# An attention layer: third parts on GpSimd, three PSUM banks for the projections, first scores amid the last group

**Trace summary.** One profiled execution on the slowest core, in us unless ns is written; L12 is line 12 of the kernel. 1 busy time (PEld: TensorE's weight loads), 2 busy tenths in 40 slices (PEclk: granted clock), 3 DMA queues, 4 the chain that ended last, 5 costly groups with the idle time before them and its releaser, 6 DMA issues. The chain is left out here.

```text
span 707.1 us, 17358 instructions
## 1 busy us (share of the span) xinstructions
PE 663.7 (94%) x5576; PEld 471.6 (67%) x5640; DVE 547.1 (77%) x1005; ACT 578.2 (82%) x825; POOL 558.8 (79%) x290
## 2 busy tenths in 40 slices
PE   3889899999999999999999999999999998899997
PEld 1444566666666666666666666666666667789897
DVE  6885878888888888888888888888888876576431
ACT  2678788998998999989999999989989986877550
POOL 2326989998989989998999999999899945283590
PEclk9899999999999999999999999999999999999999
DMA  7896698999888889988898898998988960000001
GB/s 246 294 353 218 213 372 279 292 317 297 304 297 296 292 299 291 304 298 294 303 306 295 291 313 280 301 313 304 306 284 294 298 192 1 1 0 32 30 1 60
DMA packets 68301, 172.58 MB, mean 244 GB/s; under 512 B 9265, under 2 KB 26161, under 8 KB 68273
## 3 DMA queue, kind: packets, MB, share of 16 engines
q1 hardware_dynamic: 66160, 164.86, 69.9%
q10 hardware_dynamic: 1152, 4.19, 1.6%
q0 software_dynamic: 960, 3.15, 1.3%
HBM read 161.69 MB, written 10.49 MB: 243 GB/s over the span
## 5 line engine op out<-in xcount | busy, mean ns | idle before, releaser
L677 POOL TENSOR_TENSOR ring<-ring,neg_mask 128x1024 f32<-128x1024 f32 x224 | 472.8, 2150 | 31.6 <-DMA ring<-in_bias 31.5
L716 DVE CUSTOM_DVE_ANT_0 ring<-banks,ring 128x1024 f32<-128x1024 f32 x256 | 312.4, 1221 | 69.7 <-issue 57.2
L758 ACT ACTIVATE ring<-ring,neg_max 128x1024 f32<-128x1024 f32 x256 | 294.9, 1152 | 37.2 <-DVE neg_max L716 30.1
L818 PEld LDWEIGHTS banks<-ident,ring 128*128 128x128 f32 x2048 | 236.1, 140 | 66.5 <-DVE big L734 16.1
L818 PE MATMUL banks<-ident,ring 128*128 128x128 f32 x2048 | 268.4, 274 | 4.3 <-DVE big L734 1.4
L779 ACT ACTIVATE big<-banks 128x512 f32<-128x512 f32 x320 | 182.1, 590 | 11.7 <-PE banks L818 11.7
L807 PE MATMUL banks<-k_st,q_st 128*128 128x512 bf16 x479 | 145.8, 380 | 7.6 <-issue 3.0
L831 PE MATMUL banks<-big,v_st 128*32 128x256 f32 x2048 | 136.4, 385 | 0.0
L734 DVE COPY big<-banks 128x512 f32<-128x512 f32 x192 | 131.1, 683 | 2.0 <-PE banks L818 2.0
L831 PEld LDWEIGHTS banks<-big,v_st 128*32 128x32 f32 x2048 | 53.7, 109 | 43.5 <-issue 21.0
L807 PEld LDWEIGHTS banks<-k_st,q_st 128*128 128x128 bf16 x512 | 42.4, 98 | 50.7 <-DVE neg_max L716 35.8
(11 more groups left out here) (127 smaller groups left out, 537.6 us busy)
## 6 DMA issues: line engine op xcount, KB each, us to landing
ring<-in_bias SPq DMA_DIRECT2D x248, 512.0 KB, 4.6
q_st<-q_parts SPq DMA_DIRECT2D x64, 96.0 KB, 3.9
ring<-in_bias ACTq DMA_DIRECT2D x8, 512.0 KB, 6.8
k_st<-k_parts SPq DMA_DIRECT2D x64, 64.0 KB, 3.7
k_st<-k_parts SPq DMA_DIRECT2D x32, 96.0 KB, 3.7
ctx_all<-in_x SPq DMA_DIRECT2D x2, 1024.0 KB, 9.4
big<-in_mask SPq DMA_DIRECT2D x2, 1024.0 KB, 14.3
w<-in_W POOLq DMA_DIRECT2D x2, 1024.0 KB, 7.0
```

The source lines that it names most:

```text
L677: pool.tensor_tensor(ring[:, t, :], ring[:, t, :], neg_mask[:, bass.ds(u // H, 1), t, :].rearrange("p o k -> p (o k)"), ALU.add).then_inc( ...
L716: nc.vector.tensor_tensor_reduce(out=ring[:, t, :], in0=banks[:, s:s + 2, :].rearrange("p b n -> p (b n)"), in1=ring[:, t, :], scale=-1.0, ...
L758: act.activation(ring[:, t, :], ring[:, t, :], ACT.Exp, scale=-1.0, bias=neg_max[:, parity, t:t + 1]).then_inc(probs_ready, 1)
L818: last = nc.tensor.transpose(banks[:, pt_bank(half, t), k * P:(k + 1) * P], ring[:, t, kt * P:(kt + 1) * P], ident[:, :])
```

**Timings so far.**

| what | value |
|---|---|
| time, median of three runs (range) | 709.53 us (709.01 to 709.6) |
| the profiled execution: its time, its span | 708.99 us, 707.1 us |
| busy in the span: PE, DVE, ACT, POOL | 663.7, 547.1, 578.2, 558.8 us |
| mask on GpSimd (L677), mean of 224 | 2150 ns |
| third part on VectorE (L498) at 34.86 us | 0.68 us |
| idle of GpSimd ahead of the 224 masks, in all | 31.6 us, most ended by DMA ring<-in_bias |
| first transposes of head 0 (L818) begin at | 77.98 us |

**Computes.**

```python
x = _ln(src) * (1.0 + scale) + shift          # scale and shift from the timestep
q = (x @ Wq + bq).reshape(B, S, N_HEAD, HEAD_DIM).transpose(0, 2, 1, 3)
k = (x @ Wk + bk)...; v = (x @ Wv + bv)...    # likewise
scores = einsum('bhqd,bhkd->bhqk', q / math.sqrt(HEAD_DIM), k) + attention_bias
scores = where(src_mask, -inf, scores)
probs = softmax(scores, axis=-1)
x = x + (einsum('bhqk,bhkd->bhqd', probs, v)... @ Wo + bo)
h = _ln(x) * g2 + beta2
return x + _gelu2(h @ W1 + b1) @ W2 + b2
```

**Change tried.**

- The third parts of batch 0 move from VectorE to GpSimd, so GpSimd takes all of them.
- GpSimd's order becomes: for groups 0 and 1 the sum with b_o and four third parts each; then the seven masks of head 0, with the sums and third parts of groups 2 and 3 between them.
- The projections go through three PSUM banks (2, 3, 6), not two (2, 3).
- Tile 0 of head 0 moves ahead: its scores come after the second of the last group's four projections on TensorE, its shift after the second residue on VectorE, its exponential after the third part-one on ScalarE. The last v projection comes before the scores of tile 1, not after.
- The store of x1 of a group comes before that group's own parts rather than one group ahead; in group 2 the loads of the first stacks come before it. VectorE's wait for the stores moves behind heads 0 and 1.

```diff
+QK_BANKS = (2, 3, 6)
...
@@ sync
-                if k + 1 < B * NG:
-                    store_x1(k + 1)
+                if 0 < k < NG:
+                    store_x1(k)
                 if k == NG:
...
                     load_stacks(sp, 0, 0)
+                    store_x1(NG)
                 if k == NG + 1:
                     load_stacks(sp, 1, 1)
+                    store_x1(NG + 1)
...
@@ scalar
-                    act.activation(qk_parts[k % 2][:, n, 0, :], banks[:, 2 + n % 2, :], ACT.Identity,
+                    act.activation(qk_parts[k % 2][:, n, 0, :], banks[:, QK_BANKS[(QK * k + n) % len(QK_BANKS)], :], ACT.Identity,
                                    bias=b_qk(n)).then_inc(part1_ready, 1)
...
                     convert_mask(MASKS_BESIDE * k + n, MASKS_BESIDE * k + n + 1)
+                    if k == B * NG - 1 and n == 2:
+                        exponentials(act, 0, 0, 0)
...
@@ vector
-            def third_part(k, n):
-
-                m = QK * k + n
-                dve.wait_ge(part2_ready, m + 1)
-                nc.vector.tensor_tensor(qk_parts[k % 2][:, n, 2, :], residue[m % RESIDUES],
-                                        qk_parts[k % 2][:, n, 1, :], ALU.subtract).then_inc(part3_ready[0], 1)
...
-                    if b == 0 and n > 0:
-                        third_part(k, n - 1)
                     if n < 2 and 0 < k < B * NG - 1:
                         (scale_x1, shift_x1)[n](k + 1)
-                if k + 1 < B * NG:
-                    save_v(dve, k)
-                if b == 0:
-                    third_part(k, QK - 1)
+                    if k == B * NG - 1 and n == 1:
+                        shift(dve, 0, 0, 0)
+                save_v(dve, k)
...
@@ tensor
                     last.then_inc(qk_ready, 1)
+                    if k == B * NG - 1 and n == 1:
+                        scores(pe, 0, 0, 0, 0)
                 if k + 1 < B * NG:
                     transpose_x1(k + 1)
-                    project_v(pe, k)
+                project_v(pe, k)
...
-            pe.wait_ge(xT_saved, DC + DC * NG * B)
-            scores(0, 0, 0, 0)
-            pe.wait_ge(residue_ready, 2 + QK * NG * B)
-            scores(0, 0, 1, 0)
-            project_v(pe, B * NG - 1)
+            pe.wait_ge(residue_ready, len(QK_BANKS) + QK * NG * B)
+            scores(pe, 0, 0, 1, 0)
...
@@ gpsimd
-            pool.wait_ge(mask_done, T)
-            for m in range(QK * NG, QK * NG * B):
-                k, n = divmod(m, QK)
+            def third_part(k, n):
+                m = QK * k + n
                 pool.wait_ge(part2_ready, m + 1)
                 pool.tensor_tensor(qk_parts[k % 2][:, n, 2, :], residue[m % RESIDUES],
-                                   qk_parts[k % 2][:, n, 1, :], ALU.subtract).then_inc(part3_ready[1], 1)
-                if m - QK * NG < len(POOL_MASKED):
-                    mask(0, POOL_MASKED[m - QK * NG])
+                                   qk_parts[k % 2][:, n, 1, :], ALU.subtract).then_inc(part3_ready[k // NG], 1)
+
+            for k in range(NG):
+                add_b_o(k)
+                for n in range(QK):
+                    third_part(k, n)
+            pool.wait_ge(mask_done, T)
+            mask(0, POOL_MASKED[0])
+            mask(0, POOL_MASKED[1])
+            add_b_o(2)
+            mask(0, POOL_MASKED[2])
+            third_part(2, 0)
+            third_part(2, 1)
+            mask(0, POOL_MASKED[3])
+            third_part(2, 2)
+            third_part(2, 3)
+            add_b_o(3)
+            mask(0, POOL_MASKED[4])
+            third_part(3, 0)
+            mask(0, POOL_MASKED[5])
+            third_part(3, 1)
+            third_part(3, 2)
+            mask(0, POOL_MASKED[6])
+            third_part(3, 3)
```

More of the change, by code:

```diff
@@ L90, in sem @@
             return ctx.enter_context(nc.semaphore(name))
[L92 to L98, removed]
         def as_row(name, n):
@@ L200, in layer_kernel @@
         shifted = sem("shifted")
+        masked = sem("masked")
+        scores_ready = sem("scores_ready")
+        probs_ready = sem("probs_ready")
         pt_ready = [sem(f"pt_ready{i}") for i in range(2)]
@@ L265, in save_v, with wait_apart, scores, shift @@
                     ALU.add).then_inc(v_saved, 1)
+        def wait_apart(engine, *waits):
+            targets = [(semaphore, engine.to_reg(value)) for semaphore, value in waits]
+            engine.wait_ge(consts_in, 16 * len(const_loads))
+            for semaphore, register in targets:
+                engine.wait_ge(semaphore, register)
+        def scores(pe, u, parity, t, b):
+            s = 2 * (t % 2)
+            if t == 0:
+                pe.wait_ge(stacks_in[parity], STACK_LOADS * (u // 2) + STACK_LOADS)
+            pe.wait_ge(shifted, T * u + t + 1)
+            if t in PE_MASKED:
+                for c in range(S // 512):
+                    nc.tensor.matmul(banks[:, s + c, :], ident_bf[:, :],
+                                     neg_mask[:, b, t, c * 512:(c + 1) * 512], start=True, stop=False)
+            for c in range(S // 512):
+                last = nc.tensor.matmul(banks[:, s + c, :], q_st[:, parity, t * P:(t + 1) * P],
+                                        k_st[:, parity, c * 512:(c + 1) * 512],
+                                        start=t not in PE_MASKED, stop=True)
+            last.then_inc(scores_ready, 1)
+        def shift(dve, u, parity, t):
+            s = 2 * (t % 2)
+            if t in PE_MASKED:
+                in_ring = (bias_in[t], 16 * u + 16)
+            else:
+                in_ring = (masked, len(POOL_MASKED) * u + POOL_MASKED.index(t) + 1)
+            wait_apart(dve, (scores_ready, T * u + t + 1), in_ring)
+            nc.vector.tensor_tensor_reduce(
+                out=ring[:, t, :], in0=banks[:, s:s + 2, :].rearrange("p b n -> p (b n)"),
+                in1=ring[:, t, :], scale=-1.0, scalar=NO_KEY, op0=ALU.add, op1=ALU.min,
+                accum_out=neg_max[:, parity, t:t + 1]).then_inc(shifted, 1)
+        def exponentials(act, u, parity, t):
+            act.wait_ge(shifted, LEAD + T * u + t + 1)
+            act.activation(ring[:, t, :], ring[:, t, :], ACT.Exp, scale=-1.0,
+                           bias=neg_max[:, parity, t:t + 1]).then_inc(probs_ready, 1)
         block = ctx.enter_context(nc.Block())
@@ L372, in second_part @@
                 m = QK * k + n
-                act.wait_ge(residue_ready, 2 + m + 1)
+                act.wait_ge(residue_ready, len(QK_BANKS) + m + 1)
                 act.activation(qk_parts[k % 2][:, n, 1, :], residue[m % RESIDUES], ACT.Copy)\
@@ L412, in step @@
                 dve.wait_ge(dve_step, steps[0])
-            dve.sem_inc(residue_ready, 2)
+            dve.sem_inc(residue_ready, len(QK_BANKS))
             dve.sem_inc(v_saved, 2)
@@ L515, in _ @@
                         dve.wait_ge(part3_ready[b_free], n_free + 1)
-                    nc.vector.scalar_tensor_tensor(residue[m % RESIDUES], banks[:, 2 + n % 2, :], b_qk(n),
+                    nc.vector.scalar_tensor_tensor(residue[m % RESIDUES], banks[:, QK_BANKS[m % len(QK_BANKS)], :], b_qk(n),
                                                    qk_parts[k % 2][:, n, 0, :], ALU.add, ALU.subtract)\
                       .then_inc(residue_ready, 1)
-                    if b == 0 and n > 0:
-                        third_part(k, n - 1)
                     if n < 2 and 0 < k < B * NG - 1:
                         (scale_x1, shift_x1)[n](k + 1)
-                if k + 1 < B * NG:
-                    save_v(dve, k)
-                if b == 0:
-                    third_part(k, QK - 1)
+                    if k == B * NG - 1 and n == 1:
+                        shift(dve, 0, 0, 0)
+                save_v(dve, k)
         @block.tensor
@@ L561, in _ @@
                             pe.wait_ge(xT_saved, DC + DC * k + kc + 1)
-                        last = nc.tensor.matmul(banks[:, 2 + n % 2, :], w[:, kc, c * P:(c + 1) * P],
+                        last = nc.tensor.matmul(banks[:, QK_BANKS[(QK * k + n) % len(QK_BANKS)], :], w[:, kc, c * P:(c + 1) * P],
                                                 xT[k % 2][:, kc, :], start=(kc == 0), stop=(kc == DC - 1))
                     last.then_inc(qk_ready, 1)
+                    if k == B * NG - 1 and n == 1:
+                        scores(pe, 0, 0, 0, 0)
                 if k + 1 < B * NG:
                     transpose_x1(k + 1)
-                    project_v(pe, k)
-        masked = sem("masked")
-        scores_ready = sem("scores_ready")
-        probs_ready = sem("probs_ready")
+                project_v(pe, k)
         act_saved, dve_saved = sem("act_saved"), sem("dve_saved")
@@ L684, in head, with add_b_o @@
                     mask(u, t)
-            for i in range(B * NG):
+            def add_b_o(i):
                 b, g = divmod(i, NG)
@@ L707, in _ @@
         def _(dve):
[L708 to L719, removed]
             def head(u, parity, normalises=True, ahead=True):
@@ L726, in head @@
```

(19 more changed lines are left out.)

**Forecast.** The prediction took the projections, up to head 0's first transposes at 77.98 us, as the stretch that sets the change. About 5 us lost less 2 us gained gave 3 us net, so 712.5 us, range 706 to 717 us.

**Outcome.** The edit cost 1.2% of the run time.

| | before | after |
|---|---|---|
| time, median of four runs (range) | 709.57 us (709.01 to 709.63) | 717.65 us (716.52 to 718.3) |
| ratio to before, 95% interval | | 1.0117 (1.0100 to 1.0133) |
| span of the profiled execution | 707.1 us | 716.5 us |
| head 0's first transposes begin at | 77.98 us | 86.31 us |

The change costs 8.1 us (717.65 - 709.57). The profiled execution of the kernel after is the slowest of its four, 718.3 us, and its span is 9.4 us longer than the one before. Head 0 begins 8.3 us later in it, so most of the loss is made in the projections, and what follows passes it on with little added.

A forecast was written before the change was run, and what follows sets the result against it.

The forecast's parts named there:

- The direction, slower: Whole kernel: predicted 712.5 us; slower by over 0.2% had chance 0.50, within 0.2% 0.18, faster by over 0.2% 0.32.
- about 5 us lost less 2 us gained, 3 us net: Projections up to head 0: a mixture of two cases of GpSimd delaying group 3's x1, less head 0's earlier start.
- the 5 us of the forecast: Group 3's x1 scale and shift on VectorE: about 5 us lost, taken as a mixture of two turn-taking cases.
- the 2 us: Behind group 3: a score tile two projections earlier, shift and exponential beside the last projections, head 0 about 2 us earlier.
- the first case: Group 3's x1: each of eight operations lets one GpSimd operation in before it; x1 some 10 us late, end 4 to 8.
- group 2's start as before: Little gain reaches group 2: ScalarE waits for the second mask's DMA until 46.77, then its work sets the start, 53.21.
- Reaches the end nearly whole: Behind head 0's first transposes at 77.98 us heads run at their own pace, so projection changes reach the end nearly whole.

**Why the prediction was wrong in its size and right in its cause.**

The main cause of the 8.1 us: VectorE's scaling and shifting of x1 and GpSimd's new work both read two tensors from SBUF and take turns one for one, so x1 of groups 2 and 3 comes late and TensorE waits 5.41 and 6.07 us for it. Keeping VectorE's second operand in PSUM, with every order as in the changed kernel, took the time from 717.65 to 706.85 us; in the kernel before the same edit changed nothing (709.93 us); and moving only the masks ahead in the kernel before gave 716.98 us.

- **The direction, slower, and its cause were right.** The forecast named the two engines' meeting over SBUF operands while x1 of group 3 is made, from one third part on VectorE that had been held until a GpSimd sum was through. This agrees with the Trainium skill, "SBUF — State Buffer", section "SBUF: two separate sides": of a VectorE operation with two SBUF inputs and a GpSimd operation that reads SBUF, the one that starts first holds a shared port pair for its whole instruction, and the other blocks. The trace agrees, with 6.48 us for four operations that took 1.66 us alone, and 1.65 us with one input in PSUM.
- **The step that failed is the sum, "about 5 us lost less 2 us gained, 3 us net": it had one loss, the meeting in group 3, and put two others at nothing.** In the profiled execution the meeting in group 3 made that group's x1 5.5 us later, near the 5 us of the forecast, and behind the start of the last group 2.6 us came back, near the 2 us. Left out were 3.1 us by which group 2 started late, and 2.3 us of slow clock behind TensorE's second wait. Together this is 3.1 + 5.5 + 2.3 - 2.6 = 8.3 us at head 0's first transposes.
- **That the 5 us came out near is in part luck.** The forecast had two cases, that each of the eight operations of group 3 lets one GpSimd operation in before it (x1 some 10 us late), or that VectorE keeps the turn for four in a row (a cost of 1 to 3 us), and took a value between. The rows show turns: in the scaling three operations in a row each ended just behind a different GpSimd operation (at 60.23, 62.50 and 63.79 us, behind ends at 59.95, 62.22 and 63.52). With only the masks moved ahead in the kernel before, so that GpSimd had one ready almost throughout, scale and shift took 12.50 us in place of 3.32 and the transposes of x1 came 9.1 us late, near the 10 us of the first case. In the kernel as changed they took 9.04 us, since GpSimd had only four operations ready over the eight: it stood idle 2.20 us until ScalarE had made a second part. The forecast did not have this reason for its middle value.
- **The meeting in group 2 was missed.** The forecast left group 2's start as before, since it held that ScalarE sets it. But GpSimd's sum with b_o of group 1 moved to 42.80 us (38.40 before), since it waited for a store that landed later, and together with two third parts it met group 2's shift: 5.30 us for 1.66. TensorE's transposes of that x1 began at 48.46 us, against 46.96 before and 44.49 with the operand in PSUM. The projections of group 2 began at 54.41 us, not 51.29, and ScalarE waited for them. How hard this meeting is differs between executions: with GpSimd's first mask made to wait for x1 of group 3, and the same order of work up to there, that sum began at 39.50 us and group 2's scale and shift took 2.57 and 2.56 us. That run, without the meeting in group 3, took 710.98 us; no run splits the 8.1 us between the two meetings.
- **The clock was left out.** Both waits were followed by a granted clock of 0.50: transposes and v projections behind them took 6.11 and 6.82 us, against 4.55 us at 1.00 with the operand in PSUM (44.49 to 49.04), so 1.6 us (part of the 3.1 us above) and 2.3 us on top.
- **The gain was there, and larger than forecast.** The forecast had head 0 start about 2 us earlier, and little of what the third bank and the moved third parts save reaching group 2. With the meetings gone, by the operand in PSUM, the rest of the change (third bank, third parts on GpSimd, scores among the last projections) starts group 2's projections at 49.44 us against 51.29 and head 0 at 74.04 us against 77.98. Of these 3.9 us, 2.9 reach the end (706.85 us, against 709.78 for the kernel before measured beside it).
- **"Reaches the end nearly whole" held:** 8.3 us late at head 0's first transposes, 8.1 us in the median time, and 9.4 us between the spans of the two profiled executions.

**What to carry to other kernels.**

Before work is moved into GpSimd's idle time, look at what VectorE does there: if both read two operands from SBUF, they go in turns, and a short VectorE operation can cost the length of a GpSimd one. One operand in PSUM, in a bank that is idle anyway, let both run at full speed here. And follow the moved work through the whole stage: the one meeting that was forecast came out near its size, and the earlier meeting and the slow clock behind the waits, which had no term, made the forecast wrong.

**What was not expected of the hardware.**

- In the meetings whose single operations the rows show, the turns went one for one while both had work ready, even with four VectorE operations back to back: 2.52 and 2.34 us for operations of 0.48 us each alone (the median of 16 scaling operations).
- GpSimd pays less but pays: masks took 2.31 us beside the x1 operations and 2.12 us without, third parts 1.33 and 1.45 us against 1.15.
- A scalar-tensor-tensor operation of VectorE takes the same 1.65 us for four whether its second tensor is in PSUM or in SBUF, as long as GpSimd is quiet (1.66). The move to PSUM costs next to nothing: the one operation that adds 1 to the scale row took 0.43 us there, against 0.29 us in SBUF.
- The length of a wait alone did not tell whether TensorE's clock fell. After waits of 5.41 and 6.07 us the granted clock read 0.50 right behind them, and in the kernel before a wait of 2.15 us was followed by a clock of 0.50 and four matmuls of 3.67 us in place of 1.98. But after waits of 3.57 us (with GpSimd's first mask held back) and 3.61 us (with only the masks moved ahead) the clock stayed at 1.00. No run here shows what decides.
